# Attention steps spread over the last V blocks, reloads issued by GpSimd, first normalisation on 64 partitions

## What was changed

- The statistics of the first normalisation are worked out before they are spread over the partitions, on 64 partitions x 512 instead of 128 x 1024, and afterwards copied by ACT and DVE.
- W 0 and W 1 stand before G 4 to 7 in the ring. The G tiles are used in pairs between the six parts of a quarter, and the high and low parts of h are made for each half of the tokens. xT is loaded in parts of 5, 5, 4 and 2 tiles.
- In the last three V blocks there are three attention steps in each half block instead of two, 16 in all instead of 12, and each `tr` follows two steps behind its `av` instead of four. The nine steps that stood between V and Wo are gone: steps 16 to 31 stand in Wo, u = 1 to 11.
- The sum of squares is made by four ACT instructions that accumulate, and the root is taken before DVE's reciprocal.
- The reloads of Q, K and V are issued by GpSimd instead of ACT, K before Q; those of xT for the residual too, in four loads instead of two.
- The weights W 48 and W 49 are loaded and split within V blocks 30 and 31. Some tiles of which only the mean of absolute values is taken (M) move to the Q/K stage.

```diff
...
+    XSPLIT = (0, 5, 10, 14, 16)
...
-    ring_order = [("G", i) for i in range(8)] + [("W", w) for w in range(NTS)]
+    ring_order = [("G", i) for i in range(4)] + [("W", 0), ("W", 1)]
+    ring_order += [("G", i) for i in range(4, 8)] + [("W", 2)]
     ring_order += [("G", i) for i in range(8, 32)] + [("W", NTS)]
     nm = 0
     for s in range(32):
-        if s + 2 > NTS:
-            ring_order.append(("W", s + 2))
         for j in range(2):
             ring_order.append(("G", 32 + 2 * s + j))
+            if j == 1 and 1 <= s <= 30:
+                ring_order.append(("W", s + 3))
             ring_order.append(("M", nm))
             nm += 1
-        if s % 4 == 3:
+        if s % 4 == 3 or s % 8 == 1:
             ring_order.append(("M", nm))
             nm += 1
     VB_MEANS = [2 if b < 28 else 1 for b in range(32)]
     for b in range(32):
         if b % 4 in (0, 1) and b < 28:
             ring_order.append(("W", 34 + 2 * (b // 4) + b % 4))
+        if b >= 30:
+            ring_order.append(("W", b + 18))
         for j in range(VB_MEANS[b]):
             ring_order.append(("M", nm))
             nm += 1
-    ring_order += [("W", 48), ("W", 49)]
-    for j in range(6):
-        ring_order.append(("M", nm))
-        nm += 1
-    WO_MEANS = [(1 if u < 10 else 2) for u in range(32)]
+    WO_MEANS = [(1 if u < 10 else 3 if u in (11, 13) else 2) for u in range(32)]
...
-    NAVIN = 12
-    AV_IN = {(58 + j // 2, 24 * (j % 2)): j for j in range(NAVIN)}
+    NAVIN = 16
...
+    TR_IN = {(63, 16): 14, (63, 32): 15}
...
-    AVX = 21
+    AV_WO = {}
     AV_AT = {}
-    jn = AVX
     for u in range(32):
         AV_AT[u] = []
-        while jn < 32 and len(AV_AT[u]) < 2 - u % 2:
-            AV_AT[u].append(jn)
-            jn += 1
+        for k in (0, 24):
+            if (1, 24) <= (u, k) and len(AV_WO) < 16 and (u % 2 == 0 or k == 24 * (u == 1)):
+                AV_AT[u].append(NAVIN + len(AV_WO))
+                AV_WO[u, k] = AV_AT[u][-1]
     TR_TAIL = {}
     u0 = max(u for u in range(32) if AV_AT[u]) + 1
-    for x in range(4):
-        TR_TAIL[u0 + x] = 28 + x
+    for x in range(2):
+        TR_TAIL[u0 + x] = 30 + x
+
+    def lagged(j):
+        return [j - 2] if j % 16 >= 2 else []
...
+        def qk_load(i):
+            for j, (dst, src) in enumerate(((K2, kscr), (Q2, qscr))):
+                if i == 0 and j == 0:
+                    for d in range(3):
+                        g.wait_ge(qks_done[d], 32 * (11 if d < 2 else 10))
+                elif i == 0:
+                    g.wait_ge(mvsum_done, 12)
+                elif j == 0:
+                    g.wait_ge(score_done, 2 * i)
+                for par in range(2):
+                    wp = 2 * i + par
+                    g.dma_start(
+                        out=dst[64 * par:64 * par + 64, :],
+                        in_=src[wp * 256:(wp + 1) * 256, :].rearrange("(d a) x -> d (a x)", a=4)
+                    ).then_inc(qk_ld[2 * j + par], 16)
+
+        def vg_load(u):
+            if u == 0:
+                g.wait_ge(score_done, 8)
+                for d in range(3):
+                    g.wait_ge(vs_done[d], 16 * (10 if d < 1 else 9))
+            elif u == 8:
+                for d in range(3):
+                    g.wait_ge(vs_done[d], 16 * (11 if d < 2 else 10))
+            if u >= 3:
+                g.wait_ge(av_done, 2 * (u - 3) + 2)
+            g.dma_start(
+                out=vgr(u).rearrange("p (g e) -> p g e", e=128),
+                in_=vscr.rearrange("t (j e) -> (t j) e", e=128)[
+                    u * 1024:(u + 1) * 1024, :].rearrange("(g p) e -> p g e", p=128)
+            ).then_inc(vg_ld[u % 3], 16)
+
+        def xp_load(f0, f1):
+            kb = 96 + 2 * f0 if f0 < 8 else 184 + 2 * (f0 - 8)
+            g.dma_start(
+                out=arena(kb, 512 * (f1 - f0)).rearrange("p (f t) -> p f t", t=512),
+                in_=xT[f0 * 128:f1 * 128, 0:512].rearrange("(f p) t -> p f t", p=128)
+            ).then_inc(xp_ld, 16)
+
+        for i in range(4):
+            qk_load(i)
+        for u in range(3):
+            vg_load(u)
+        g.wait_ge(dt_done, 16)
+        xp_load(3, 8)
+        xp_load(12, 16)
+        for u in range(3, 9):
+            vg_load(u)
+        xp_load(0, 3)
+        vg_load(9)
+        g.wait_ge(v_done, 32)
+        xp_load(8, 12)
+        vg_load(10)
+        un = 11
...
+            while un < 16 and 2 * (un - 3) + 1 in [j for w in range(u + 1) for j in AV_AT[w]]:
+                vg_load(un)
+                un += 1
...
-        s_.activation(STS, pbk[5], AF.Copy).then_inc(sts_done, 1)
+        s_.wait_ge(ones_set, 1)
+        s_.activation(ppt[:, 13:14], ones128[:, 0:1], AF.Sqrt)
+        s_.wait_ge(ln_rcp, 1)
+        s_.activation(STS[0:64, :], SV, AF.Sqrt).then_inc(ln_sqrt, 1)
         crow(0, 0)
-        s_.wait_ge(ln_rcp, 1)
-        s_.activation(PROWA, PROWA, AF.Sqrt).then_inc(ln_sqrt, 1)
...
-        def rms_root(j):
+        def av_slot(j):
+            ms = rmst[:, (j % 4) * 4:(j % 4) * 4 + 4]
             rr = rmst[:, 80 + (j % 4) * 4:84 + (j % 4) * 4]
-            s_.wait_ge(rms_rcp, j + 1)
-            s_.activation(rr, rr, AF.Sqrt, scale=(1.0 - LAM_INIT) ** 2).then_inc(rms_sqrt, 1)
-
-        def av_slot(j):
             s_.wait_ge(av_done, j + 1)
-            if j >= 1:
-                s_.wait_ge(rms_rcp, j)
-            s_.activation(SQV, pbk[2 + j % 4], AF.Square).then_inc(avsq_done, 1)
-            if j % 2 == 1 and j // 2 + 3 < 16 and j // 2 + 3 != 8:
-                vg_load(j // 2 + 3)
-            if j >= 1:
-                rms_root(j - 1)
-            if j >= 4:
-                a_hi(j - 4)
+            for x in range(4):
+                s_.activation(SQV[:, x * 128:(x + 1) * 128],
+                              pbk[2 + j % 4][:, x * 128:(x + 1) * 128], AF.Square,
+                              accum_out=ms[:, x:x + 1])
+            s_.drain()
+            s_.activation(rr, ms, AF.Sqrt, bias=ppt[:, 12:13],
+                          scale=1.0 / (128.0 * (1.0 - LAM_INIT) ** 2)).then_inc(rms_sqrt, 1)
+            for i in lagged(j):
+                a_hi(i)
...
-                for j in range(4 * (b - 29), 4 * (b - 28)):
+                for j in range(6 * (b - 29), min(6 * (b - 28), NAVIN)):
                     av_slot(j)
-            for j in range(VB_MEANS[b]):
-                mean(m)
-                m += 1
-            if b == 28:
-                s_.wait_ge(score_done, 8)
-                s_.wait_ge(vs_done[0], 16 * 10)
-                s_.wait_ge(vs_done[1], 16 * 9)
-                s_.wait_ge(vs_done[2], 16 * 9)
-                for u in range(3):
-                    vg_load(u)
+                    if b >= 30 and j % 6 == 0:
+                        w_hi(18 + b)
+                    if j % 6 == 3:
+                        for x in range(VB_MEANS[b]):
+                            mean(m)
+                            m += 1
+            else:
+                for j in range(VB_MEANS[b]):
+                    mean(m)
+                    m += 1
             if 1 <= b < 28:
                 v_spill(b - 1)
+        a_hi(14)
+        a_hi(15)
...
+        gemv_rows(0, 0, (0, 1, 2, 3))
...
-            for w in range(NTS):
-                if g == 0:
-                    t.wait_ge(wlo_done, w + 1)
-                for half in range(2):
+            for half in range(2):
+                for w in range(NTS):
+                    if g == 0 and half == 0:
+                        t.wait_ge(wlo_done, w + 1)
                     mm = proj_part(w, half, g)
                     if g == 3:
                         mm.then_inc(proj_done, 1)
-                if g < 3 and w == 0:
-                    gemv_rows(g + 1, 0, (0, 1, 2, 3))
-                if g < 3 and w == 1:
-                    mod_turn(g + 1, 0)
-                    gemv_rows(g + 1, 1, (0, 1))
-            if g < 3:
-                gemv_rows(g + 1, 1, (2, 3))
-                mod_turn(g + 1, 1)
+                        continue
+                    step = NTS * half + w
+                    if step == 0:
+                        gemv_rows(g + 1, 0, (0, 1))
+                    elif step == 1:
+                        gemv_rows(g + 1, 0, (2, 3))
+                    elif step == 2:
+                        mod_turn(g + 1, 0)
+                        gemv_rows(g + 1, 1, (0, 1))
+                    elif step == 3:
+                        gemv_rows(g + 1, 1, (2, 3))
+                    elif step == 4:
+                        mod_turn(g + 1, 1)
...
                         av(j)
-                        if j >= 4:
-                            tr(j - 4)
+                        for i in lagged(j):
+                            tr(i)
+                    if (vb, k) in TR_IN:
+                        tr(TR_IN[(vb, k)])
...
-        for j in range(NAVIN, AVX):
-            av(j)
-            tr(j - 4)
-
         for u in range(32):
             h = u // 16
-            if AV_AT[u]:
```

(167 more changed lines are left out.)

92 lines of the change are left out of this document (18 added, 74 removed).

## The program it belongs to

```python
DIM, H, D = 2048, 16, 64            # x: (1, 8192, 2048)
mod = (silu(c) @ wmod)              # six vectors of 2048: sa, ca, ga, sb, cb, gb
h = layernorm(x) * (1 + ca) + sa
q = split_qk(h @ Wq.T) * D ** -0.5  # 32 half-heads of 64, per token
k = split_qk(h @ Wk.T)
v = (h @ Wv.T).reshape(b, n, H, 2 * D)
att = softmax(einsum('bnqd,bnkd->bnqk', q, k))      # 32 x 32 for every token
diff = att[:, :, :H, :H] - lam * att[:, :, H:, H:]  # 16 x 16 for every token
out = einsum('bnah,bhnd->bnad', diff, v)
out = out * rsqrt(mean(out * out, axis=-1) + EPS) * (1 - LAM_INIT)
x = x + ga * (out.reshape(b, n, DIM) @ Wo.T + bo)
h = layernorm(x) * (1 + cb) + sb
# feed-forward: 8-bit activations, ternary weights, Hadamard transform before w_down
x = x + gb * h_bitlinear(silu(bitlinear(h, w_gate)) * bitlinear(h, w_up), w_down)
```

## Where the time went without the edit

| what | value |
|---|---|
| time, median of 3 runs | 3209.29 us (3197.54 to 3386.55) |
| time of the profiled execution | 3203.11 us |
| its span, slowest core (core 1) | 3201.3 us |
| spans of the 8 cores | 3175.7 to 3201.3 us |
| PE busy | 2993.6 us, 94% |
| DVE busy / ACT busy | 1823.9 us, 57% / 1371.6 us, 43% |
| PE busy in 0 to 240 us | 173.3 us of 240 |
| PE busy in 240 to 800 us | 560 us of 560 |
| PE busy in 1200 to 1320 us | 87.0 us of 120 |
| DMA moved over the span | 265 GB/s |

### Profiler output for the unedited kernel

The page is one execution under the profiler, slowest core; times in us unless marked ns, Lnnn a source line. Parts: engine busy times, 40 slices in busy tenths (PEclk is TensorE's granted clock), DMA queues, the critical chain, the costliest instruction groups (busy, mean ns, idle before and its releaser), DMA issues.

```text
span 3201.3 us, 49509 instructions; the slowest of 8 cores (3175.7 to 3201.3 us)
## 1 busy us (share of the span) xinstructions
PE 2993.6 (94%) x19204; PEld 1746.2 (55%) x19204; DVE 1823.9 (57%) x1909; ACT 1371.6 (43%) x1342; POOL 156.3 (5%) x224
## 2 busy tenths in 40 slices
PE   5779999999899997899998999999999987989999
PEld 1234444444688887544443444444444433878888
DVE  4433332323133236654667887687687698988741
ACT  4243332423345444556866566665665511101100
POOL 0000000000000000000001120011011010000000
PEclk8889999999999999899999999999999998989999
DMA  8799997979989895759997899889889764676753
GB/s 280 236 317 321 294 322 240 326 232 319 275 246 288 276 282 182 262 191 320 316 331 281 274 287 292 269 267 313 279 275 327 254 231 157 225 250 203 273 177 138
DMA packets 192581, 850.76 MB, mean 266 GB/s; under 512 B 16480, under 2 KB 73824, under 8 KB 110816
## 3 DMA queue, kind: packets, MB, share of 16 engines
q1 hardware_dynamic: 97552, 680.06, 65.0%
q10 hardware_dynamic: 70800, 83.63, 9.3%
q0 software_dynamic: 24000, 83.90, 6.8%
HBM read 746.87 MB, written 100.66 MB: 265 GB/s over the span
## 4 chain that ended last, share of the span: by engine, by line
PE 66%; DMA 13%; DVE 8%; DVEq 4%; ACT 4%; issue 3%; ACTq 1%; another core or an unknown queue 0%; SPq 0%; POOL 0%; POOLq 0%
PE PS L1476 20%; PE PS L1228 19%; PE PS L1302 8%; PE PS L1533 7%; PE PS L1419 6%; DMA AR<-kscr 3%; DMA AR<-wgP 2%; DMA AR<-wP 2%; DMA AR<-wuP 1%; DMA AR<-uscr 1%; PE PS L1328 1%; ACT AR L1057 1%; DMA AR<-wmP 1%; DVEq L2174 1%; PE PS L1242 1%
## 5 line engine op out<-in xcount | busy, mean ns | idle before, releaser
L1476 PE MATMUL PS<-AR 128*128 128x512 bf16 x4096 | 914.9, 382 | 0.4 <-ACT AR L1024 0.4
L1476 PEld LDWEIGHTS PS<-AR 128*128 128x128 bf16 (+1 forms) x4096 | 395.6, 99 | 504.3 <-issue 56.2
L1228 PE MATMUL PS<-AR 128*128 128x512 bf16 x2784 | 607.5, 382 | 11.4 <-ACT AR L863 11.4
L834 ACT ACTIVATE AR<-AR 128x2048 f32<-128x2048 f32 x192 | 371.2, 1935 | 365.7 <-DMA AR<-wgP 244.8
L1533 PE MATMUL PS<-AR 128*128 128x256 bf16 x4096 | 463.6, 277 | 28.5 <-DVE AR L2092 17.8
L1644 DVE TENSOR_TENSOR AR<-AR 128x2048 bf16<-128x2048 f32 x80 | 184.2, 2302 | 496.9 <-ACT AR L829 496.8
L1228 PEld LDWEIGHTS PS<-AR 128*128 128x128 bf16 x2784 | 274.1, 99 | 343.9 <-issue 19.9
L1533 PEld LDWEIGHTS PS<-AR 128*128 128x128 fp8e4 x4096 | 406.6, 99 | 84.9 <-issue 32.1
L1057 ACT ACTIVATE AR<-AR,ppt 128x2048 int16<-128x2048 f32 x192 | 376.6, 1989 | 49.2 <-DMA AR<-wgP 22.6
L1302 PE MATMUL PS<-AR 128*128 128x256 bf16 x3072 | 347.4, 275 | 0.0
L1419 PE MATMUL PS<-AR 128*128 128x512 bf16 x1536 | 339.3, 382 | 4.2 <-ACT AR L1024 4.2
(11 more groups left out here) (188 smaller groups left out, 2412.8 us busy)
## 6 DMA issues: line engine op xcount, KB each, us to landing
AR<-wgP SPq DMA_DIRECT2D x128, 1024.0 KB, 9.7
AR<-wuP SPq DMA_DIRECT2D x128, 1024.0 KB, 10.4
AR<-wdP SPq DMA_DIRECT2D x128, 1024.0 KB, 9.3
AR<-wmP SPq DMA_DIRECT2D x96, 1024.0 KB, 11.4
AR<-wP SPq DMA_DIRECT2D x80, 1024.0 KB, 10.5
AR<-tD SPq DMA_DIRECT2D x64, 1024.0 KB, 5.7
AR<-uscr ACTq DMA_DIRECT2D x12, 2048.0 KB, 23.3
tD<-AR POOLq DMA_DIRECT2D x64, 256.0 KB, 9.4
```

Source lines behind the costliest of these rows:

```text
L834: s_.activation(sl, sl, AF.Abs, accum_out=redp[:, m:m + 1]).then_inc(mean_done, 1)
L1228: mm = t.matmul(bank, wt[:, ci * 128:(ci + 1) * 128], HH[:, half, q, ci, :], start=(k == 0), stop=(k == 47))
L1476: mm = t.matmul(bank[:, :], w[:, ci * 128:(ci + 1) * 128], H2Q[h][:, ci * 512:(ci + 1) * 512], start=(ci == 0), stop=(ci == 15))
```

## A guess before measuring

TensorE (PE), busy 94% of the span, was taken to bound the kernel, so the change could win only its idle time. 3205 - 47 - 7 - 17 gave about 3134; the forecast was 3137 us, between 3105 and 3175.

## Measured

Change in run time: -1.6%.

The changed kernel takes 3154.49 us (median of 4), the kernel before 3204.92 us beside it: 50 us less. The ratio is 0.9835, with a 95% interval of 0.9809 to 0.9862, so the change is under 2%: less than the 68 us (2.1%) forecast, inside its range. One of the four executions of each kernel took over 180 us longer than the others, and ratios leave such executions out.

What follows compares the result with a forecast made beforehand.

Steps and rivals of the forecast that it cites:

- the turn from V to Wo: Between V's last matmuls and Wo: PE's 58 us stretch loses 44 us of idle; with stalls in V, net 47 us.
- the first scores: PE idles 10 us in 860 to 900 us; K loaded earlier, nothing queued behind ACT: 7 us with the later groups.
- the start: PE waits 17.4 us for G tiles and 16.4 us for h; shorter statistics and earlier W tiles win 17 us.
- Three waits of about 4 us each: In the last V blocks: they fall away, since tr no longer trails a late result.
- The nine steps' own work: Between V and Wo: nine attention steps, 0.91 us for av and about 0.63 us for tr each, some 14 us.
- other waits: In the last V blocks: three steps in a half block load ACT almost fully, giving 5 to 8 us of new stalls.
- the same 40 MB must arrive: At the start: the bytes to load stay the same, so only 17 us were counted.
- The strongest way to the other side: GpSimd's V reloads come late, the 44 us return as waits inside V, the start stays DMA-bound: about 3215 us.

## Review

### Why the prediction was right in sum, and where it was not

The forecast was 3137 us (3105 to 3175), about 68 us faster; measured were 3154.49 us, 50 us faster. It gave "faster by over 2%" a chance of 0.58 and "within 2%" 0.39, and the second came. It named three places: the turn from V to Wo (47 us), the first scores (7 us) and the start (17 us). All three gave less than that by the stages: 34.5, about 0 and 12 us, as means of the cores.

**The main cause.** The turn from V to Wo carries the gain. TensorE (PE) stood there for a gap of 52.7 us (mean of the cores), and 0.2 us are left of it. In the gap it had waited 29.7 us for the end of an attention step's chain over ACT and DVE, and it was busy 22.6 us at a granted clock of 0.70. V grew by 10.2 us and Wo by 7.8, since the nine attention steps that stood in the gap now stand there; net 34.5 us. With the start put back as it was, the rest of the change alone gave a ratio of 0.9907; with all of it, 0.9835. The start gives the rest: 12 us by the stages, 18 us at the last matmul between these two kernels, 23 us by the ratios with some 11 us of doubt either way (an estimate from their intervals).

**The turn: right place, 34.5 us instead of 47.** Two terms were mis-sized.
- The gap was taken as 58 us, from the last `av` (a step's matmuls) on the chain of waits at 1251 us, behind which 24 matmuls of V were still to come. It was 54.3 us on that core (V's last matmul at 1255.0 us, Wo's first at 1309.3), 52.7 on the mean.
- Three waits of about 4 us each within V were to fall away as well. They were not there. The reading came from the chain of waits, which leaves PE for ACT and DVE for 4.6 us at a time (start, duration, what; L1359 is `tr`, a step's transposes):

```profile
1225.12 0.91 PE PS L1348 x8
1226.17 0.61 ACT AR L955
...
1230.61 0.63 PE PS L1359 x4
1231.24 2.62 PE PS L1302 x24
```

PE goes on with V matmuls meanwhile. Its own waits for the same results, from 820 to 1250 us, are 1.9 us in sum:

```profile
PE PS L1359 <- DVE AR L1737: 1.9, 3, 0.7
```

The nine steps' own work was counted as 14 us, from rows at the full clock. V and Wo grew by 18.0 us, so some 4 us of other waits came with it, against 5 to 8 us forecast. The forecast's own terms (58 less 14, and 12, less 5 to 8) give 48 to 51 us, of which it took 47.

**The turn: the cause was only half named.** The prediction gave the whole gain to the place of the steps. Put back between V and Wo, with all else changed, they left a gap of 24.3 us, and the kernel stayed at 0.9875. The parts, one run after the other, in us and as means of the cores:

| kernel | gap | in it, PE waits for a step's end | and for the reload of V | granted clock | V and gap | V, gap and Wo |
|---|---|---|---|---|---|---|
| before | 52.7 | 29.7 | 0 | 0.70 | 471.5 | 836.1 |
| reloads by GpSimd alone | 46.3 | 14.6 | 8.8 | 0.70 | 469.2 | 837.1 |
| and 8 tiles (6 mean tiles, W 48, W 49) out of the gap, and the new start | 32.6 | 14.0 | 0.2 | 0.80 | 456.5 | 828.5 |
| and the new form of a step | 24.3 | 4.6 | 4.3 | 0.84 | 444.0 | 810.3 |
| and the steps among V and Wo (the changed kernel) | 0.2 | | | | 429.1 | 801.6 |

Up to the end of Wo the reloads gave nothing, the tiles with the new start 9 us, the new form 18 us and the new place 9 us. By V and gap alone they are 2, 13, 13 and 15 us, but the new place lengthens Wo, from 366.3 to 372.5 us, and the new form shortens it. The ratios have the form before the place too: 0.995 to 0.9875, and 0.9875 to 0.9835, though the last two intervals overlap. The second and third row come from another chip than the fourth, on which the feed-forward stage, the same in all of them, takes longer (1526.4 and 1523.2 us against 1518.1, cores 0 to 3), and the cores differ by several us, so only the order of size is shown.

The waits say what each part did. The reloads by GpSimd halved the wait for a step's end. Taking the tiles out (a mean tile is a weight tile of which ACT takes only the mean of absolute values) did not shorten that wait (14.6 and 14.0 us); what fell was the wait for the reload of V, from 8.8 to 0.2 us, as the DMA share in the gap fell from 0.89 to 0.53, and PE worked at a higher clock. That the tiles' transfers were what delayed the reload is argued from this and not shown by a run of its own, as this row has the new start too. The new form cut the wait for a step's end from 14.0 to 4.6 us. It hands a result from ACT to DVE once where the old one went from ACT to DVE, back to ACT and to DVE again.

**Reloads by GpSimd: no gain shown.** The forecast counted 7 us at the first scores. PE waited there 8.5 us before and 8.2 us after (mean of the cores); only the name of the wait changed, from K to Q, the one now loaded last. These are core 1's lines from 780 to 910 us, before and after:

```profile
PE PS L1328 <- DMA AR<-kscr: 10.3, 1, 10.3
```

```profile
PE PS L1364 <- DMA AR<-qscr: 9.5, 1, 9.5
```

In the gap, ACT had stood 8.5 and 4.7 us behind the issues of two reloads. With the reloads alone moved to GpSimd the issue no longer held ACT, but PE now waited for the reload of V, in V and the gap 10.6 us as a mean of the cores, where it had not waited before. From issue to landing a reload took 9.6 us instead of 6.7 (median on the slowest core, 1180 to 1310 us), and V and gap together fell by only 2.3 us. The Trainium skill, "DMA: Bandwidth & Descriptors" (Issuing engines are not separate DMA queues), says that transfers from all engines end on the same 16 DMA engines, and that another issuer saves only issue time. The trace agrees: ACT's stops behind an issue went, and half of PE's wait for a step's end with them, but the reloads landed no sooner.

**The start: 17 us forecast, 12 by the stages, by another way.** W 3, the first weight after the split first products, began 29.2 us earlier, nearly twice the forecast; then the Q/K stage took 16.9 us more. That the two come near the forecast together is in part luck. PE's wait for h (the normalised input) fell from 17.4 to 1.5 us, as a mean of the cores, and its wait for the modulation's weight tiles rose from 15.4 to 23.1 us. Its wait for a free PSUM bank did not fall: it was 11.9 us, ahead of W 3, and is 18.6 us, all but 1 us of it behind, so about 11 of the 29 us are this wait, moved and not won. What the prediction missed is this consumer: the bank's eviction stands in ACT's order behind tiles of the ring that carries all weights, and these came no sooner, at a DMA share of 0.98. Spreading the stores that held ACT for 12.8 us there left a wait of 14.6 us in one place; moving ten mean tiles behind that eviction removed it, and the stage fell from 635.8 to 619.9 us. But V then took 10.0 us more, since the reload of Q came late (18.4 us of wait instead of 8.2). The early lead was thus spent against a full transfer path, first at one wait and, with that removed, in good part at the next. The prediction's words that the same 40 MB must arrive were the right caution; that the debt would come due behind the start, in another stage, was not in it.

**The strongest way to the other side**, late reloads of V, did not come in the changed kernel: they delayed PE by 2.6 us in sum as a mean of the cores, 4.3 us on the slowest. It did come with the reloads alone moved: 10.6 us, up to 18.1 us on one core. With the eight tiles gone from that stretch and the new start it was 2.0 us.

### What to carry to other kernels

When small dependent steps stand alone between two dense stages, look at what else each engine does between two of them and at how often a step goes back and forth between engines: here the shorter chain of a step gave at least as much as hiding the steps among other matmuls. A part of the chain of waits that runs over another engine is not idle time of PE; look at PE's own waits before counting it. Taking a hold off one engine pays only as far as the transfers behind it come in time. A stage that starts earlier on a full transfer path keeps its lead only as far as the next thing that needs those bytes, so look for the first place behind it where a wait can come back, and check whether a wait was removed or only moved across the line between two stages.

### What was unexpected of the hardware

- A DMA-issuing instruction on ACT's queue held the engine for long while the transfers were full, at a DMA share of 0.99 and more: 12.0 us for three stores (12.8 us idle), 10.0 us for one reload of 512 KB (8.5 us idle). In the kernel with the ten mean tiles moved, six stores took 19.6 us to issue, and ACT went on 0.2 us after that; the view puts its 17.9 us of idle time down to PE, but the issue ended last. At other times one takes 0.37 us.

```profile
182.44 19.56 ACTq L915 DMA_DIRECT2D qscr<-AR  x6
202.16 3.71 ACT L902 ACTIVATE AR<-AR 128x2048 bf16<-128x2048 f32 x2 [17.88 <-PE PS L1265]
```

- Taking such a hold away gave no measurable time in two places: with the stores spread, ACT waited for the ring's tiles instead (the stage took 636.3 and 635.8 us), and with the reloads by GpSimd, PE waited for the reloads.
- Four squares of 128 columns with an accumulated sum each take ACT about 1.1 us in place of 0.6 us for one of 512 columns, and spare DVE a reduction of 0.69 us and a small instruction of 0.17 us, with their waits.
